# Moving fillers, input moments and image sums within the pipeline of a fused temporal-filter and convolution kernel

### What is the reference?

```python
x = x + L0(_gn(x), W_weight)                   # _gn: group norm, 32 groups of 4 channels
x = x + L1(_gn(x), weight, bias, delta, coded)
# L0: softmax over 5 taps of W_weight @ x, 4 heads; each frame becomes the weighted
#     sum of itself and of the four frames before it in its clip
weights = jax.nn.softmax(jnp.einsum('tbc,oc->tbo', xt, W_weight).reshape(T, B, H, K), axis=-1)
out = jnp.einsum('tbhrk,tbhk->tbhr', win, weights)
# L1: fake quantisation per group of 16 channels, then a 3x3 convolution 128 -> 128
q = jnp.clip(jnp.round(xg / step), -n, n - 1.0) * step
out = lax.conv_general_dilated(x_q, weight, (1, 1), ((1, 1), (1, 1))) + bias
```

### What was edited?

On TensorE, the input moments of iteration 1 stand ahead of its first fillers. The fillers of iteration 1 become 4, 4, 4, 4, 4 where they were 5, 2, 4, 4, 4. Iteration 0 gets 4 fillers behind the wait for the first scaled weights and 2 behind a wait for the third product of chunk 0. On VectorE, the sums of chunk c-1 move from behind the probabilities to a place ahead of the maximum, in iterations 1 to 6.

```diff
@@ TensorE, loop over c
                 convolve(c - 2, 0, 9)
+                if c >= 1:
+                    moments(0, c + AHEAD - 1)
                 if c == 1:
                     pe.wait_ge(ws_ready, 3)
-                    keep_warm(5)
-                if c >= 1:
-                    moments(0, c + AHEAD - 1)
+                    keep_warm(4)
                 spread_tap(c, 3)
                 if c == 0:
                     pe.wait_ge(ws_ready, 1)
+                    keep_warm(4, conv_ps[0][:, 0:P])
                     turn_weights(2)
                 if c == 1:
-                    keep_warm(2)
+                    keep_warm(4)
                 convolve(c - 2, 9, 18)
                 moments(1, c - 1)
...
                 convolve(c - 2, 24, 28)
+                if c == 0:
+                    pe.wait_ge(prod_ready, tap_count(0, 2))
+                    keep_warm(2, tap_ps[1][:, 0, 0:P])
                 spread_tap(c + 1, 0)
@@ VectorE, loop over c
                 finish(c - 3, 1)
+                image_sums(c - 1)
                 taps_maximum(c + 1)
                 shifted_logits(c + 1)
                 product(c, 1)
...
                 probabilities(c + 1)
-                image_sums(c - 1)
                 product(c, 2)
```

### Where does the old version spend its time?

One profiled execution on the slowest core, in us unless ns is written; L12 is line 12 of the kernel. 1 busy time (PEld: TensorE's weight loads), 2 busy tenths in 40 slices (PEclk: granted clock), 3 DMA queues, 4 the chain that ended last, 5 costly groups with the idle time before them and its releaser, 6 DMA issues.

```text
span 119.9 us, 2063 instructions
## 1 busy us (share of the span) xinstructions
PE 105.0 (88%) x590; PEld 84.1 (70%) x590; DVE 89.1 (74%) x258; ACT 68.7 (57%) x235; POOL 70.2 (59%) x100
## 2 busy tenths in 40 slices
PE   1897998499799988997998799989999899999980
PEld 1784975239486877676767677776797788898970
DVE  1679779552969897689986849999994999983610
ACT  0676748465475879977869864848357506203100
POOL 6057711906469986419899872559988099446000
PEclk9999999855558999999999999999999999999998
DMA  3799740000000000220020210201022022004042
GB/s 85 204 336 313 201 133 3 0 3 5 0 0 0 3 5 0 67 67 0 1 74 3 67 66 6 67 0 67 5 67 67 3 72 67 0 0 134 7 133 67
DMA packets 9179, 7.19 MB, mean 60 GB/s; under 512 B 826, under 2 KB 9038, under 8 KB 9166
## 3 DMA queue, kind: packets, MB, share of 16 engines
q1 hardware_dynamic: 8720, 7.01, 18.8%
q10 hardware_dynamic: 446, 0.01, 0.2%
HBM read 3.81 MB, written 3.21 MB: 59 GB/s over the span
## 4 chain that ended last, share of the span: by engine, by line
PE 31%; POOL 25%; DVE 21%; issue 9%; DMA 6%; ACT 6%; DVEq 1%; POOLq 0%
POOL x_sb L774 16%; PE conv_ps L385 9%; DMA x_sb<-in_x_dram 6%; PE conv_ps L400 5%; POOL rstd L728 5%; PE tap_ps L375 5%; DVE prod L937 4%; PE front_ps L322 3%; DVE x_sb L1017 3%; PE tap_ps L400 3%; DVE x_sb L941 2%; ACT u L633 2%; DVE q L1006 2%; PE front_ps L331 2%; POOL x_sb L783 2%
## 5 line engine op out<-in xcount | busy, mean ns | idle before, releaser
L774 POOL TENSOR_TENSOR x_sb<-x_sb,prod 128x784 f32<-128x784 f32 (+3 forms) x26 | 39.5, 1520 | 21.6 <-DVE prod L937 14.4
L385 PE MATMUL conv_ps<-q,w_hi 128*128 128x364 f32 (+1 forms) x144 | 50.6, 351 | 0.1
L385 PE MATMUL conv_ps<-q,w_lo 128*128 128x364 f32 (+1 forms) x144 | 48.8, 339 | 0.0
L385 PEld LDWEIGHTS conv_ps<-q,w_hi 128*128 128x128 f32 x144 | 27.3, 189 | 3.8 <-issue 3.1
L385 PEld LDWEIGHTS conv_ps<-q,w_lo 128*128 128x128 f32 x144 | 27.3, 190 | 0.9 <-issue 0.6
L633 ACT ACTIVATE u<-x_sb,sh,scl 128x196 f32<-128x196 f32 x32 | 16.0, 561 | 11.8 <-POOL sh L752 6.6
L728 POOL TENSOR_TENSOR rstd<-ve,neg_half 128x4 f32<-128x4 f32 x15 | 15.2, 1015 | 11.7 <-DVE ve L874 11.7
L375 PE MATMUL tap_ps<-rows,sel 64*128 64x392 f32 (+1 forms) x64 | 16.9, 470 | 2.7 <-DVE prod L937 0.8
L937 DVE TENSOR_TENSOR prod<-g_sb,tap_ps 128x784 f32<-128x784 f32 (+3 forms) x24 | 18.1, 756 | 0.7 <-PE tap_ps L375 0.7
L521 ACT ACTIVATE g_sb<-x_sb,sh,rstd 128x196 f32<-128x196 f32 x32 | 15.1, 541 | 0.6 <-POOL sh L738 0.6
L1006 DVE TENSOR_SCALAR q<-u 128x392 fp32r<-128x392 f32 x16 | 8.9, 558 | 8.7 <-ACT u L633 8.2
(11 more groups left out here) (113 smaller groups left out, 141.4 us busy)
## 6 DMA issues: line engine op xcount, KB each, us to landing
x_sb<-in_x_dram SPq DMA_DIRECT2D x8, 392.0 KB, 4.0
out_dram<-x_sb SPq DMA_DIRECT2D x16, 196.0 KB, 2.3
wc_raw<-in_L_conv_weight_dram SPq DMA_DIRECT2D x1, 576.0 KB, 5.2
wd_raw<-in_L_conv_W_weight_dram ACTq DMA_DIRECT2D x1, 10.0 KB
delta_sb<-in_L_conv_delta_dram ACTq DMA_DIRECT2D x1, 0.5 KB
coded_sb<-in_L_conv_coded_dram ACTq DMA_DIRECT2D x1, 0.5 KB
bias_sb<-in_L_conv_bias_dram ACTq DMA_DIRECT2D x1, 0.5 KB
```

Of the source, the lines that this page charges most:

```text
L385: return pe.matmul(o, weights[:, dy * KS + dx, :], q[:, pair, r0 + dy - 1:r1 + dy - 1, c0 + 2 * (dx - 1):c1 + 2 * (dx - 1)], **flags)
L774: pool.tensor_tensor(xs, xs, prod[c % 2][j][:, f * PX:CW], ALU.add).then_inc(added, 1)
```

### How fast was the old version?

| | before |
|---|---|
| median of 3 runs | 122.48 us (122.31 to 122.88) |
| profiled execution | 121.68 us, span of its profile 119.9 us |
| TensorE matmul busy | 105.0 us (88%) |
| VectorE busy | 89.1 us (74%) |
| GpSimd busy | 70.2 us (59%) |
| ScalarE busy | 68.7 us (57%) |

### What did the forecast say?

The prediction took a relay to bound the kernel: GpSimd's adds, VectorE's products, then TensorE. Terms -1.3 + 0.5 + 1.4 + 2.0 = +2.6 us on 122.48 gave about 125; it predicted 124.9 us, range 121.8 to 128.0.

### What happened to the run time?

New time over old: 1.0644, so slower.

The changed kernel took 130.36 us (129.96 to 131.50, 4 runs) against 122.68 us (122.31 to 122.91, 4 runs) for the kernel before: ratio 1.0644, 95% interval 1.0571 to 1.0718, 7.7 us slower. The profiled execution took 129.96 us, span 128.2 us, 8.3 us longer than before.

What follows compares the result with a forecast made beforehand.

Steps and rivals of the forecast that it cites:

- the clock stays up at the head, and GpSimd's adds end about 3 us earlier: Iteration 0: six fillers likelier than not keep TensorE's clock up; GpSimd's three adds end near 39.3 us instead of 42.31.
- VectorE must wait in iterations 2, 4 and 6, in 4 and 6 for 2.3 us, and then sum: Ahead of the maximum, VectorE idles until GpSimd's last add, 2.3 us in iterations 4 and 6, then sums for 0.96 us.
- iteration 2 leaves 1.3 us of the 3: Iteration 2: the wait eats most of the 3 us won ahead of it, leaving a win of 1.3 us.
- iteration 3 costs 0.5: Iteration 3: product 1 comes 0.9 us later and GpSimd gets 0.5 back, net about +0.5 us.
- iteration 4 costs 1.4: Iteration 4: VectorE's wait and sums ahead of the maximum, against 0.9 us back later, net about +1.4 us.
- iteration 6 costs 2.0: Iteration 6: VectorE's wait and sums ahead of the maximum, net about +2.0 us.
- the 0.9 us given back later: VectorE: the sums no longer stand ahead of the later product, which gives 0.9 us back.
- TensorE stands idle in iteration 2, which may drop its clock again and cost more: Iteration 2: TensorE idles some 3 us, which may drop its clock; a possible further cost, given no size.
- the waits may be hidden behind TensorE's queue of convolution: Iterations 4 and 6: TensorE's convolution hides the waits, the clock holds, the 3 us survive: about 119.5 us; faster 0.2.

### Why the time went up three times as far as forecast

The main cause of the 7.7 us is the image sums in front of the maximum. With the sums alone put back the kernel took 117.91 us against 122.57 for the kernel before; with the sums alone moved it took 132.93. In iterations 2, 4 and 6 GpSimd's last add of the chunk ends after VectorE is ready for the maximum. VectorE then stood idle 2.15, 2.36 and 2.50 us, then summed for 0.97 us, and TensorE stood idle 3.18, 2.29 and 3.17 us ahead of the fourth tap. Behind each of these gaps TensorE's clock fell to half, 1.2 GHz. With 13, 9 and 13 more fillers in the gaps (matmuls whose results nothing reads) the waits on VectorE stayed at 7.0 us in all, the clock held, and the kernel took 126.38 us. So the clock's part is 4.0 us: about half of the net loss of 7.7, and a third of the 12.4 us between the changed kernel and the one with its sums put back.

This is close to what the Trainium skill describes in TensorE: Matmul & The Clock Gate, section "HAM oscillation — how this bites in real kernels": an idle wait between bursts of matmuls puts the clock back to half, and the next burst starts cold. The trace agrees in iterations 2 and 6, where the gaps end at 42.6 and 93.7 us and the clock is at 0.50 as the work resumes. In iteration 4 it differs: the work resumed at 68.30 us at full clock, and the clock was at 0.50 only by 70.0 us, with TensorE busy.

The loss can be laid out along two milestones of GpSimd, in us: the end of its last add of a chunk, and the start of the inverse square root of that chunk's second normalisation (the root), which follows in the next iteration. The sum of each column is the start of the last root; the columns differ from the kernel before by 8.3 and 4.8 us in all.

| stretch | before | changed | changed, gaps filled |
|---|---|---|---|
| to the last add of chunk 1 | 42.31 | 39.66 | 39.42 |
| iteration 2: from it to the root of chunk 1 | 3.99 | 7.18 | 5.79 |
| from there to the last add of chunk 3 | 18.51 | 18.49 | 19.51 |
| iteration 4: from it to the root of chunk 3 | 4.48 | 6.16 | 5.80 |
| from there to the last add of chunk 5 | 17.61 | 19.29 | 18.16 |
| iteration 6: from it to the root of chunk 5 | 2.80 | 7.22 | 5.78 |
| start of the root of chunk 5 | 89.70 | 98.00 | 94.46 |

Point by point:

- **Forecast: the clock stays up at the head, and GpSimd's adds end about 3 us earlier.** Right, 2.65 us earlier. Without the six fillers of iteration 0 the clock fell again there and 2.6 us of the win were gone. With the sums in their old place, where no wait eats it, the win at the head is worth 4.7 us.
- **Forecast: VectorE must wait in iterations 2, 4 and 6, in 4 and 6 for 2.3 us, and then sum.** Right in place and size (2.15, 2.36 and 2.50 us).
- **Forecast: iteration 2 leaves 1.3 us of the 3, iteration 3 costs 0.5, iteration 4 costs 1.4, iteration 6 costs 2.0.** This is what the waits cost without the clock, and the column with the gaps filled is its test. There iteration 2 leaves 1.1 us (2.89 less 1.80), the stretch of iteration 3 costs 1.0, iteration 4 costs 1.3, that of iteration 5 0.55 and iteration 6 costs 3.0. The sum is 4.8 us in the profile and 4.0 us by the ratio 1.0328, where 2.6 us were forecast. About half of what is missing is iteration 6, mis-sized by 1.0 us, and the rest is mostly the odd iterations: 0.5 us too little in 3, and nothing at all for 5. In iteration 6 the wait, the sum of 0.96 us and the 0.9 us given back later make 2.4 us of VectorE's own time, and 2.0 were put down. The other 0.6 is TensorE: nine matmuls of convolution stand between the fourth tap and the moments of chunk 5, and VectorE waited 0.80 us for the moments even at full clock, where it waited 0.18 before.
- **The same test against the kernel with the sums put back**, where the clock holds as well: its last root starts at 86.20 us, so the sums in their new place cost 8.3 us there (94.46 less 86.20), where the forecast's terms give 5.6 (1.7 of the 3 us in iteration 2, then 0.5, 1.4 and 2.0). The win was mis-sized too, 3.5 us at that root where 3 were forecast, and hid a part of this.
- **Forecast: TensorE stands idle in iteration 2, which may drop its clock again and cost more.** This is the step that failed. The idle was seen, but as a chance outside the sum, and for iteration 2 alone. The clock fell in all three even iterations, and this was worth 4.0 us, more than the whole sum. The same gap that was counted as a delay of the tap had a second price: the convolution behind it at half speed, and in program order behind that the moments. In iteration 6 of the changed kernel VectorE waited 2.23 us for TensorE's moments.
- **Forecast: the waits may be hidden behind TensorE's queue of convolution**, the way to a faster kernel. It did not happen: TensorE works in program order, the tap that waits stands ahead of the convolution, and TensorE stood idle 3.18, 2.29 and 3.17 us.

The direction was right and the size was not: 124.9 us, 121.8 to 128.0, were forecast, and 130.36 measured.

Two terms remain unsplit. The 1.3 us of the odd iterations were measured by a kernel with the sums in front in these alone, and no run took iterations 4 and 6 one at a time. What the moments in their new place and the new filler counts of iteration 1 win together, without the six fillers of iteration 0, is 2.0 us by the ratio and about 0.9 us between executions at the same mean clock (0.94); the two were not tried one at a time.

### What carries over to other kernels?

An operation that waits for another engine should stand behind everything that is ready and on which others wait; moved forward it holds up its whole queue, and a half of a good change can hide behind it (here 4.7 us of win under 12 us of loss). When a change opens a gap on TensorE, price it twice, once as the delay and once as the work behind it at half clock, for every iteration that repeats the gap. Size fillers by what one takes in the trace (here 0.23 us each): with twice too many of them the kernel took 132.51 us, more than with none.

### What did the runs show of the hardware that was not expected?

- **The clock fell behind a gap of 2.29 us, and only after work had resumed.** In iteration 4 TensorE had been at full clock and busy for 3.63 of the 4 us up to 66.0, stood idle 2.29 us up to 68.30, worked again at full clock, and was at 0.50 by 70.0 us.
- **A filler of 128 x 128 in fp32 is two matmul records.** 26 of them are 52 records in 6.05 us, 0.23 us for one filler at full clock.
- **A subtraction on VectorE and adds on GpSimd held each other up.** The subtraction that makes the low weights (w_lo) took 1.35 us before, where it started at 37.20. In the changed kernel it started at 33.17, 0.3 us behind the start of an add, and took 2.75 us. By the chain of waits that add ended at 34.72, and the next one, started at 34.85 while the subtraction ran, took 2.79 us where one takes 1.88. The Trainium skill, SBUF — State Buffer, section "SBUF: two separate sides", calls the port pair that the two engines share an exclusive lock, held for the whole instruction, which a VectorE operation with two SBUF inputs takes too, against a GpSimd operation that reads SBUF; both long durations agree with it. On VectorE it cost nothing here, as VectorE went on to wait for GpSimd anyway. On GpSimd it is 0.9 us ahead of the very add that VectorE waits for in iteration 2, but it is no part of the difference: the three adds of chunk 1 took 6.81 us here and 6.83 before, against 5.90 and 5.94 for those of chunk 3.

```profile
37.20 1.35 DVE L1043 TENSOR_TENSOR w_lo<-ws,w_hi 128x1152 fp32r<-128x1152 f32 x1
```

```profile
33.17 2.75 DVE L1047 TENSOR_TENSOR w_lo<-ws,w_hi 128x1152 fp32r<-128x1152 f32 x1
...
32.90 1.82 POOL x_sb L778
...
34.85 2.79 POOL x_sb L778
```
